# Nine Gelu biases for the convolution edges, and depthwise taps in two strips of 24 rows

### What is the reference?

```python
x = x + _L0_conv_ref(_gn(x), sigma_x, sigma_y, opacity)   # Gaussian splatting in 48 x 48 patches, clipped to 0..1
x = x + _L1_conv_ref(_gn(x), dw_w, dw_b, pw_w, pw_b, cv_w, cv_b)

def _L1_conv_ref(x, dw_w, dw_b, pw_w, pw_b, cv_w, cv_b):
    ll, ch, cv, cd = _haar_dwt(x)                      # four subbands of 48 x 48
    sub = jnp.stack([jnp.swapaxes(s, -1, -2) for s in (ll, ch, cv, cd)], axis=2)
    t = sub.reshape(B, C4, H // 2, W // 2)             # 128 channels
    t = _conv2d(t, dw_w, dw_b, groups=C4, pad=1)       # depthwise 3 x 3
    t = _conv2d(t, pw_w, pw_b, groups=1, pad=0)        # pointwise 128 x 128
    t = _conv2d(t, cv_w, cv_b, groups=1, pad=1)        # 3 x 3, 128 -> 128
    t = jax.nn.gelu(t, approximate=False)
    ...
    return _haar_idwt(ll2, ch2, cv2, cd2)
```

### What does the change do?

- The edge matmuls of each group are gone. The Gelu bias has nine values (three row places by three column places), and the Gelu of a group is three instructions, or six where it holds row 0 or row 47.
- Taps 2 to 7 are made in two strips of 24 rows. A strip waits for the same strip of the tap before.
- The last tap, the f16 high part and the low part of an image are made in three parts of 16 rows instead of six of 8.
- The moments of images 2 and 3 are sent by ScalarE's queue, behind `squares(3, 1)`, and no longer by the sync engine's between the subbands of tiles 2 and 3. One Gelu of image 0 moves ahead of `squares(3, 1)`.
- GpSimd normalises both halves of the subbands of images 2 and 3; ScalarE did the right half.

```diff
...
 LOW = [(max(r0, HALF), r1) for r0, r1 in GROUPS if r1 > HALF]
 DR = 8
 ND = PATCH // DR
+PARTS = 3
 SUB = HALF * PATCH
 SP = PATCH * PATCH
 PAD = PATCH + 2
...
 
 EDGE_HI, EDGE_LO = 0, 32
 KE = EDGE_LO + TAPS
-SIDES, ENDS, ALL = 0, 2 * PATCH, 2 * PATCH + 2
-EDGE_W = ALL + 1
+EDGE_W = 9
 
 
 def edge_table():
...
     t = np.zeros((P, EDGE_W), np.float32)
     for tap in range(TAPS):
         dr, dc = tap // 3 - 1, tap % 3 - 1
-        inside = lambda h, w: 0 <= h + dr < PATCH and 0 <= w + dc < PATCH
-        for row in (EDGE_HI + tap, EDGE_LO + tap):
-            for h in range(PATCH):
-                for side in range(2):
-                    t[row, SIDES + 2 * h + side] = -DS * (not inside(h, side * (PATCH - 1)))
-            for end in range(2):
-                t[row, ENDS + end] = -DS * (not inside(end * (PATCH - 1), 1))
-            t[row, ALL] = DS
+        for place in range(9):
+            h, w = (0, 1, PATCH - 1)[place // 3] + dr, (0, 1, PATCH - 1)[place % 3] + dc
+            for row in (EDGE_HI + tap, EDGE_LO + tap):
+                t[row, place] = DS * (0 <= h < PATCH and 0 <= w < PATCH)
     return t
 
 
...
 
         TAP_ORDER = [4] + [t for t in range(TAPS) if t != 4]
         W_BANKS = [[8], [0, 1, 2, 3], [4, 5, 6, 7]]
-        NEED = [-(-min(r1 + 1, PATCH) // DR) for _, r1 in GROUPS]
+        PLACES = [(0, 1), (1, PATCH - 1), (PATCH - 1, PATCH)]
+        NEED = [-(-min(r1 + 1, PATCH) * PARTS // PATCH) for _, r1 in GROUPS]
 
         def groups_of(n):
 
...
 
         ROW_PARTS = [(range(0, 2), 0, SPLAT_GROUPS[1][1]), (range(2, NG), SPLAT_GROUPS[2][0], PATCH)]
 
+        def moments(queue, q):
+
+            queue.wait_ge(sq_done, 2 * NG * (q + 1))
+            queue.wait_ge(x1_done, 4 * (q + 1))
+            queue.wait_ge(negm_done, q + 1)
+            for b in range(PB * q, PB * (q + 1)):
+                for n in range(2):
+                    p0 = 64 * (b % PB) + 32 * n
+                    queue.dma_start(gmom[:, MOM * (2 * b + n):MOM * (2 * b + n + 1)],
+                                    mom[p0:p0 + 32, MOM * q:MOM * (q + 1)].unsqueeze(1).to_broadcast([32, 4, MOM])
+                                    ).then_inc(mom_in[q], 16)
+
         def norm_subbands(b, t):
 
             return (tpad[:, b % 2, 1:PATCH + 1, 1 + HALF * t:1 + HALF * (t + 1)],
...
 
         def halves(b, g):
 
-            return u[:, b % 2, :, DR * g:DR * (g + 1), :]
+            return u[:, b % 2, :, 2 * DR * g:2 * DR * (g + 1), :].rearrange("p s (g h) w -> p s g h w", h=DR)
 
         def tap_w(t):
 
...
                     p0 = 64 * b + 32 * half
                     sp.dma_start(x_sb[p0:p0 + 32, 1, :], xv[PB + b, half]).then_inc(x_in[2], 16)
 
-            def moments(q):
-
-                sp.wait_ge(sq_done, 2 * NG * (q + 1))
-                sp.wait_ge(x1_done, 4 * (q + 1))
-                sp.wait_ge(negm_done, q + 1)
-                for b in range(PB * q, PB * (q + 1)):
-                    for n in range(2):
-                        p0 = 64 * (b % PB) + 32 * n
-                        sp.dma_start(gmom[:, MOM * (2 * b + n):MOM * (2 * b + n + 1)],
-                                      mom[p0:p0 + 32, MOM * q:MOM * (q + 1)].unsqueeze(1).to_broadcast([32, 4, MOM])
-                                      ).then_inc(mom_in[q], 16)
-
             def subbands(t):
 
                 sp.wait_ge(cols_done[t], 1)
...
             sp.wait_ge(so_dram, 16)
             sp.dma_start(arow, scratch[1, :].partition_broadcast(P)).then_inc(so_row, 16)
             subbands(0)
-            moments(0)
+            moments(sp, 0)
             subbands(1)
             subbands(2)
-            moments(1)
             subbands(3)
             residual_in(0)
             residual_in(1)
...
 
                 pool.wait_ge(ht_in[b], 64)
                 if b >= 2:
-                    pool.wait_ge(dw_done, ND * (b - 1))
+                    pool.wait_ge(dw_done, PARTS * (b - 1))
                 out_, in_, scale, bias = norm_subbands(b, 0)
                 pool.tensor_scalar(out_, in_, scale, bias, ALU.mult, ALU.add).then_inc(tpad_left, 1)
+                if b >= 2:
+                    out_, in_, scale, bias = norm_subbands(b, 1)
+                    pool.tensor_scalar(out_, in_, scale, bias, ALU.mult, ALU.add).then_inc(tpad_right, 1)
 
             def borders(t, done):
 
...
                 act.wait_ge(ht_in[b], 64)
                 if b == 1:
                     act.wait_ge(tr_done, TILES * TB)
-                if b >= 2:
-                    act.wait_ge(dw_done, ND * (b - 1))
                 out_, in_, scale, bias = norm_subbands(b, 1)
                 act.activation(out_, in_, ACT.Identity, scale=scale, bias=bias).then_inc(tpad_right, 1)
 
...
                     act.wait_ge(gbias_done, 1)
                 for g in range(0, ND, 2):
                     if b >= 2:
-                        act.wait_ge(u_lo_done, ND * (b - 1) + g + 2)
+                        act.wait_ge(u_lo_done, PARTS * (b - 1) + g // 2 + 1)
                     act.activation(depth(b)[:, g:g + 2], tap_in(b, 0)[:, g:g + 2], ACT.Identity, scale=tap_w(0),
                                    bias=dwc[:, TAPS:TAPS + 1]).then_inc(tap0_done, 1)
 
...
                     act.wait_ge(splat_done, TILES * NG)
                 if b >= 2:
                     act.wait_ge(cv_done, NG * (b - 1))
-                for g in range(ND):
-                    act.wait_ge(dw_done, ND * b + g + 1)
-                    act.activation(halves(b, g)[:, 0], depth(b)[:, g], ACT.Copy).then_inc(u_hi_done, 1)
+                for g in range(PARTS):
+                    act.wait_ge(dw_done, PARTS * b + g + 1)
+                    act.activation(halves(b, g)[:, 0], depth(b)[:, 2 * g:2 * g + 2], ACT.Copy).then_inc(u_hi_done, 1)
 
             def gelu(b, groups):
                 for g in groups:
...
                     act.wait_ge(cv_done, n + 1)
                     if g == 0 and b >= 2:
                         act.wait_ge(yp_in[b - 2], 64)
-                    act.activation(y[b % 2][:, r0 * PATCH:r1 * PATCH], bank_out[n % 2][:, 0:(r1 - r0) * PATCH], ACT.Gelu,
-                                   bias=gbias, scale=cscale).then_inc(gelu_done, 1)
+                    src = bank_out[n % 2][:, 0:(r1 - r0) * PATCH].rearrange("p (h w) -> p h w", w=PATCH)
+                    dst = y[b % 2][:, r0 * PATCH:r1 * PATCH].rearrange("p (h w) -> p h w", w=PATCH)
+                    for rows in PLACES[1], PLACES[0], PLACES[2]:
+                        h0, h1 = max(rows[0], r0) - r0, min(rows[1], r1) - r0
+                        if h0 >= h1:
+                            continue
+                        for w, (w0, w1) in enumerate(PLACES):
+                            place = 3 * PLACES.index(rows) + w
+                            ins = act.activation(dst[:, h0:h1, w0:w1], src[:, h0:h1, w0:w1], ACT.Gelu,
+                                                 bias=gbias[:, place:place + 1], scale=cscale)
+                    ins.then_inc(gelu_done, 1)
 
             def gelu_back(b, groups):
 
...
             gelu_back(0, range(1))
             squares(2, 1)
             squares(3, 0)
+            gelu_back(0, range(1, 2))
             squares(3, 1)
-            gelu_back(0, range(1, NG))
+            moments(act, 1)
+            gelu_back(0, range(2, NG))
             depth_hi(1)
-            normalise_subbands(2)
             tap0(2)
-            gelu_back(1, range(1))
-            normalise_subbands(3)
-            gelu_back(1, range(1, NG - 1))
+            gelu_back(1, range(NG - 1))
             depth_hi(2)
             tap0(3)
             gelu_back(1, range(NG - 1, NG))
...
 
                 for g, (r0, r1) in enumerate(GROUPS):
                     n = NG * b + g
-                    pe.wait_ge(u_lo_done, ND * b + NEED[g])
+                    pe.wait_ge(u_lo_done, PARTS * b + NEED[g])
                     if n >= 2:
                         pe.wait_ge(gelu_done, n - 1)
                     o = bank_out[n % 2][:, 0:(r1 - r0) * PATCH].rearrange("p (r c) -> p r c", c=PATCH)
...
                                              u[:, b % 2, us, h0 + dr:h1 + dr, c0 + dc:c1 + dc],
                                              start=(t == TAP_ORDER[0] and ws == 0 and us == 0),
                                              stop=(t == TAP_ORDER[-1] and ws == 1), skip_group_check=True)
-                        if t == TAP_ORDER[0]:
-
-                            pe.matmul(o[:, :, 0:PATCH:PATCH - 1], edge_w[0:KE, :],
-                                      edge[0:KE, SIDES + 2 * r0:SIDES + 2 * r1].rearrange("p (r c) -> p r c", c=2),
-                                      start=False, stop=False, skip_group_check=True)
-                            for end, row in ((0, 0), (1, PATCH - 1)):
-                                if r0 <= row < r1:
-                                    pe.matmul(o[:, row - r0, 1:PATCH - 1], edge_w[0:KE, :],
```

(43 more changed lines are left out.)

### What did one profiled run look like?

The page is one execution under the profiler, slowest core; times in us unless marked ns, Lnnn a source line. Parts: engine busy times, 40 slices in busy tenths (PEclk is TensorE's granted clock), DMA queues, the critical chain, the costliest instruction groups (busy, mean ns, idle before and its releaser), DMA issues.

```text
span 245.4 us, 3461 instructions
## 1 busy us (share of the span) xinstructions
PE 204.6 (83%) x1349; PEld 127.7 (52%) x1349; DVE 189.8 (77%) x257; ACT 108.8 (44%) x179; POOL 123.1 (50%) x80
## 2 busy tenths in 40 slices
PE   0106969799999999996999940799999999999992
PEld 0005748468878878784444420244454444544450
DVE  1798878995499839999999439799969999428075
ACT  2527797412887457044995111751147113311120
POOL 0669989923700170000499913569960399971000
PEclk9999999999999999999999995599999999999999
DMA  7999300000051450000003989945236932477916
GB/s 192 229 248 195 109 3 0 0 7 6 4 167 39 69 131 0 0 3 0 1 3 64 218 154 233 222 96 136 50 73 178 207 75 48 70 140 190 272 38 159
DMA packets 13188, 24.73 MB, mean 101 GB/s; under 512 B 6754, under 2 KB 7796, under 8 KB 12148
## 3 DMA queue, kind: packets, MB, share of 16 engines
q1 hardware_dynamic: 9908, 19.58, 35.3%
q10 hardware_dynamic: 3264, 4.93, 8.9%
HBM read 6.16 MB, written 4.72 MB: 44 GB/s over the span
## 4 chain that ended last, share of the span: by engine, by line
PE 46%; issue 13%; POOL 13%; DVE 9%; SPq 8%; DMA 7%; ACT 4%; DVEq 0%; POOLq 0%
PE psum L980 33%; PE psum L921 9%; POOL kt L554 7%; DMA x_sb<-in_x_dram 3%; SPq L456 3%; DVE psum L1151 3%; SPq L443 3%; DMA ht<-hp 2%; PE psum L899 2%; POOL r_sb L376 2%; POOL r_sb L375 1%; DMA small<-small 1%; SPq L429 1%; DVE x_sb L1212 1%; DVE small L1028 1%
## 5 line engine op out<-in xcount | busy, mean ns | idle before, releaser
L980 PE MATMUL psum<-xt_u,cv_t 128*128 128x470 f16 (+5 forms) x540 | 109.8, 361 | 13.1 <-DVE xt_u L1172 13.1
L980 PEld LDWEIGHTS psum<-xt_u,cv_t 128*128 128x128 f16 x540 | 51.6, 99 | 62.3 <-DVE xt_u L1172 11.6
L921 PE MATMUL psum<-kt,xt_u 128*128 128x280 f16 (+14 forms) x648 | 76.8, 276 | 3.1 <-POOL kt L554 2.9
L921 PEld LDWEIGHTS psum<-kt,xt_u 128*128 128x128 f16 x648 | 59.1, 99 | 18.3 <-POOL kt L554 4.2
L1151 DVE SCALAR_TENSOR_TENSOR psum<-xh_t,dwc,psum 128x2304 f32<-128x2304 f32 (+2 forms) x45 | 66.3, 1498 | 2.3 <-ACT psum L746 1.5
L766 ACT ACTIVATE kt<-psum,small 128x480 f32<-128x480 f32 (+1 forms) x20 | 14.7, 734 | 60.8 <-PE psum L980 60.8
L1151 DVE SCALAR_TENSOR_TENSOR acc<-xh_t,dwc,acc 128x2304 f32<-128x2304 f32 (+2 forms) x15 | 22.4, 1530 | 4.2 <-ACT acc L746 4.0
L704 ACT ACTIVATE r_sb<-psum,small 128x480 f32<-128x480 f32 (+1 forms) x20 | 12.0, 636 | 25.9 <-PE psum L921 25.9
L375 POOL TENSOR_TENSOR r_sb<-x_sb 128x1152 f32<-128x1152 f32 x2 | 6.1, 3054 | 28.1 <-DVE x_sb L1073 28.1
L1073 DVE SCALAR_TENSOR_TENSOR x_sb<-r_sb,x_sb 128x960 f32<-128x960 f32 (+1 forms) x8 | 14.0, 1768 | 5.0 <-ACT r_sb L704 5.0
L899 PE MATMUL psum<-cst,xh_t 128*128 128x128 f32 x72 | 12.8, 305 | 4.4 <-DVE xh_t L1259 2.8
(11 more groups left out here) (130 smaller groups left out, 217.7 us busy)
## 6 DMA issues: line engine op xcount, KB each, us to landing
ht<-hp SPq DMA_DIRECT2D x16, 288.0 KB, 5.5
kt<-kt ACTq DMA_DIRECT2D x12, 288.0 KB, 4.5
r_sb<-x_sb SPq DMA_DIRECT2D x12, 288.0 KB, 6.4
out_dram<-r_sb SPq DMA_DIRECT2D x12, 288.0 KB, 4.6
x_sb<-in_x_dram SPq DMA_DIRECT2D x4, 576.0 KB, 13.8
x_sb<-in_x_dram SPq DMA_DIRECT2D x4, 288.0 KB, 5.8
x_sb<-in_x_dram SPq DMA_DIRECT2D x4, 192.0 KB, 7.7
cvw<-in_L_conv_cv_w_dram SPq DMA_DIRECT2D x1, 576.0 KB, 16.2
```

Source lines behind the costliest of these rows:

```text
L921: last = pe.matmul(o[:, lo - r0:hi - r0, c0:c1], xt[:, xs, t % 2, n, :], src[:, lo - ROWS[a][0]:hi - ROWS[a][0], :], start=(first and (xs, ...
L980: last = pe.matmul(o[:, h0 - r0:h1 - r0, c0:c1], cv_t[:, ws, t, :], u[:, b % 2, us, h0 + dr:h1 + dr, c0 + dc:c1 + dc], start=(t == TAP_ORD ...
```

### What were the times without the change?

| what | value |
|---|---|
| time, median of 3 | 247.61 us (246.53 to 247.66) |
| profiled execution: own time, span | 247.22 us, 245.4 us |
| TensorE matmul busy | 204.6 us (83%) |
| VectorE busy | 189.8 us (77%) |
| ScalarE busy | 108.8 us (44%) |
| GpSimd busy | 123.1 us (50%) |
| convolution matmuls L980, 540 of them | 109.8 us |
| inner and other taps in PSUM, L1151, 45 of them | 66.3 us |
| Gelu L766, 20 of them | 14.7 us, 734 ns each |

### What was expected?

Bounds: the tensor engine's 11.22 us idle before image 1, then back-to-back convolution to the end. Sum: 247.6 - 5.3 (moments) + 0.3 (half taps) - 2.0 (edge matmuls) + 1.0 (last Gelu) = 241.6 us; predicted 241.5, range 238.5 to 244.0.

### What happened to the run time?

Run time went down by 2.5%.

The changed kernel took 240.88 us (median of 4 runs, 240.42 to 241.67) where the kernel before took 247.29 us beside it: ratio 0.9748, 95% interval 0.9711 to 0.9785, so 6.4 us or 2.5% faster. The profiled execution has a span of 238.9 us against 245.4 us. In every ratio here, runs more than 1.5% above the fastest of their kernel are left out, while the medians are of all runs; it matters for the kernel of experiment 1 alone, with 245.03 us over ten runs and 244.19 us over the seven that count.

What follows compares the result with a forecast made beforehand.

Steps and rivals of the forecast that it cites:

- The moments: Before image 1: issued from the scalar queue, they were to be there at about 139.8 instead of 145.05 us, minus 5.3.
- The last squares: On the scalar engine before the issues: ended at 131.0 us before, now behind one Gelu and its store, about 2 us.
- The four issues: On the scalar queue after the last squares: some 0.6 us each, the last out at about 135.5 us.
- the last landing: After the last moment issue: a landing of 3.4 to 5 us on busy DMA engines, at about 139.8 us.
- Half taps: On the vector engine ahead of image 1: tap halves cost perhaps 0.3 us more.
- the edge matmuls: In the convolution: removing 0.12 us for each of 15 groups on the chain, and a little for end rows, gives minus 2.0.
- two PSUM banks hide the longer Gelu except in the last group: In the convolution groups: three to six small Gelu instructions a group stay hidden by two banks, except in the last group.
- a few us of slack on VectorE: In the images after image 1: the vector engine keeps a few us of slack.
- The last Gelu: At the end of the kernel: the last group's Gelu of 0.67 us grows by about 1.0 us.
- the slow start of image 1: At image 1's start: the idle gap stays about 5 us, so the half-clock start stays and nothing is won there.
- the other outcome: Whole kernel: moments as late as before, tensor engine fed late in every image, 249.5 us; slower was given 0.03.

Runs made afterwards that it cites:

- experiment 1: The changed kernel with only the moments of images 2 and 3 sent by the sync queue again; 245.03 us over ten runs, ratio 0.9903.

### Why was the prediction right, and which terms were off?

**The main cause of the measured 6.4 us is that the moments of images 2 and 3 leave earlier, by another queue.** They left the sync queue between two sets of subband transfers, from 136.98 us, and VectorE stood 7.12 us in front of them with the taps of image 1 unfinished, while TensorE stood 11.22 us. Sent by ScalarE's queue behind the last squares they leave from 133.83 us, and TensorE starts image 1 at 150.12 instead of 154.79 us. With this move and the one Gelu that goes ahead of the squares the kernel took 242.73 us (4.0 us faster). The changed kernel with the moments alone put back on the sync queue took 245.03 us, 1.0% under the kernel before in place of 2.5%.

- The moments were forecast at 139.8 us, 5.3 earlier; they were used at 140.44 us, 4.7 earlier than 145.14. Three terms of this step were off. The last squares, with one Gelu and its store ahead of them, ended at 133.80 us and not at about 133. The four issues were put at 0.6 us each and took 4.87 us in all, near the 5.31 us on the sync queue. Against that, the last landing was charged at least 3.4 us after the fourth issue, while the 3.36 us of the kernel before already begin with the fourth issue; counted that way it was 2.78 us. The misses nearly cancel, and that is luck.
- Of the 4.7 us, 3.15 are the earlier first issue. The other 1.56 are a shorter time from the first issue to the last landing, 6.51 us instead of 8.07. The Trainium skill, page "DMA: Bandwidth & Descriptors", section "Issuing engines are not separate DMA queues", says that transfers started by different engines end on the same 16 DMA engines, and that another issuing engine saves only its sequencer's time. By that rule the transfers themselves would be no faster, and the traces leave it open: with the early moments alone it was 7.62 us, and 7.80 us when the changed kernel sent them by the sync queue. Why it varies was not traced.
- ScalarE's queue had a price. Its next Gelu waited behind the four issues, TensorE waited 2.15 us for that Gelu, and the convolution of image 0 ended 0.94 us later. Here this fell into the pause before image 1 and cost nothing; the prediction did not name it.
- Half taps were charged 0.3 us ahead of image 1. From the use of the moments to the start of image 1 it took 9.65 us before and 9.68 after, so the strips and the parts of 16 rows together neither gave nor cost anything there. With whole taps put back the changed kernel took 240.22 us against 240.88, no difference clear of the noise, and two halves take 2.67 us where a whole tap with its wait takes 2.66.
- The step that was mis-sized most is the edge matmuls: "0.12 us for each of 15 groups on the chain", 2.0 us in all. The chain shows 0.12 us for such a matmul, but a full group went from 5.70 to 5.47 us, so its price is 0.23. With one Gelu instruction a group (and the edge biases left out), which removes most of the waits, images 1 to 3 took 80.6 us instead of 83.9. The weight load ahead of it was 0.09 us for 41 rows, against a mean of 99 ns for the loads of 128 rows; the Trainium skill, page "TensorE: Matmul & The Clock Gate", section "LDWEIGHTS (loading the stationary operand)", says that the load's time goes by columns and not by rows, and these rows agree. That the other half of the 0.23 us is this load, which a matmul of 20 columns can't cover, fits but was not tried alone.
- That two PSUM banks hide the longer Gelu except in the last group failed in two groups. The Gelu of a group took 0.67 to 0.75 us and now takes 1.24 to 1.96. Where ScalarE first has depthwise steps of a later image (high parts, and in one case a first tap), the Gelu behind them ends too late for the group after the next: waits of 0.69 and 0.38 us. With one Gelu instruction a group 0.23 us was left. The prediction gave later images a few us of slack on VectorE. Its data for image 3 were indeed ready 2.7 us early, but the second wait comes through it all the same, since the Gelu on ScalarE stands behind a copy that waits for VectorE. The larger price of the edge matmuls and these waits together leave 1.9 us of gain in images 1 to 3, so the forecast of 2.0 us for that stretch came out by two errors of opposite sign.
- The last Gelu was charged 1.0 us at the end and cost about 0.1. It did grow from 0.67 to 1.9 us, but VectorE's additions for the last rows start on groups that are ready and run 3.52 us instead of 3.43; the longer Gelu is needed only by the last of their three steps, and delays it by about 0.1 us.
- That the slow start of image 1 stays was right. TensorE stood 5.61 us instead of 11.22; the granted clock still fell to 0.50, the lower of its two levels, 4 us after TensorE had stopped, and was up again about 5 us after the restart. The first Gelu of image 1 starts 8.1 us after its first matmul in both kernels.
- The normalising on GpSimd and the parts of 16 rows have no term in the sum, and neither was tried alone. With the moments back on the sync queue the rest of the change still gave 2.4 us, and the nine biases alone gave 0.6 us (interval -0.3 to 1.5), so 1 to 2 us of the gain are not told apart between the biases and these two.

So the total was near (241.6 us in the sum, 240.88 measured) by the right main cause, and partly by luck. The forecast of the other outcome, 249.5 us, needed moments as late as before and waits in every image; the moments came earlier, and the waits came in two groups. Of the smaller terms, the edge matmuls gave 1.2 us more than forecast, the Gelu waits took 1.1 us that were not forecast, and the 1.0 us at the end did not come.

### What carries over to other kernels?

Look at what a small transfer stands behind in its queue. Here four transfers of 7.5 KB, issued by the same engine as 288 KB transfers and between two sets of them, held up two engines; sent by the queue of the engine that had just finished their data, they gave 4 us. Then look at what stands behind them in the new queue: each issue took 0.64 to 1.68 us of ScalarE's time, and its next Gelu waited. Price a small matmul by the length of the group around it (start to start, with and without), not by its own row. And when a long wait goes, the next engine is near: here 1.9 of the 3.2 us saved on TensorE came through, as longer Gelus stood behind the next image's steps on ScalarE.

### What did the runs show of the hardware that was not expected?

The kernels that send the moments by the sync queue scattered more from run to run: 244.41 to 248.10 us (kernel before, 19 runs), 244.46 to 247.63 us (nine biases alone, 10 runs) and 241.78 to 246.07 us (changed kernel with the moments back, 10 runs), against 240.42 to 241.67 us (changed), 242.18 to 242.84 us (moments alone), 239.48 to 240.65 us (whole taps) and 238.98 to 240.33 us (one Gelu instruction a group), 4 runs each. Part of this is the number of runs: four runs of the kernel before, taken beside the changed one, span only 246.53 to 247.66 us. In all of them the moments travel while the DMA engines are busy for most of the time; which transfer is late there was not traced further.

A pause of 2.31 us was once followed by the low clock too. In the changed kernel with whole taps TensorE stood that long and resumed at 139.74 us; from 141 to 144 us the granted clock was 0.53 and then 0.50, and the last group of image 0 took 6.05 us. In the changed kernel a pause of 2.15 us at the same place was followed by a granted clock of 1.00 and a group of 4.38 us. One window of each, whole taps first:

```profile
142.00:143.00 1.00, 1.00 (x5) 0.49 (x4) 1.00 (x1) 0.00 (x0) 0.75 (x4) 0.50 0.97 120
142.00:143.00 1.00, 1.00 (x8) 0.61 (x7) 1.00 (x1) 0.00 (x0) 0.91 (x3) 1.00 1.05 128
```

Which of the two such a pause brings was not tried further.
